# A graph layer: one tile per reordered payload, unpaced clears, earlier edge attributes and a first filter inside the place loop

### Which function is being tuned?

```python
def ssp(t):
    return jax.nn.softplus(t) - LOG2

h = jnp.maximum(_layernorm(x, axis=-1), 0.0)
g = h @ W_in2f
Wij = (ssp(edge_attr @ W_f1 + b_f1) @ W_f2 + b_f2) * edge_weight[:, None]
agg = segment_sum(g[idx_j] * Wij, idx_i, num_segments=n_atoms)   # idx_i = src, idx_j = dst
return x + ssp(agg @ W_o1 + b_o1) @ W_o2 + b_o2
```

### Which lines change?

Each of the 16 payloads gets a tile of its own (`pay_out`, in memory that the last stage uses later), and four one-hot tiles alternate instead of two; `SCRATCH` goes from chunk 30 to chunk 23 of `rows_io`. The clears follow the list of SyncE without waiting for gathers: 8 between payload stores, 10 after the read-back, then 2 per source row. Edge attributes are loaded ahead of biases and weights, and the src columns are prepared ahead of them. The payload products use banks 3 and 4, and the first filter is issued after the ninth payload. VectorE's setup work (columns, biases, bias parts, statistics) is interleaved with the place loop. Loads of x ahead of the last stage are asked in another order. `LOWS`, `CUTS` and `EARLY_GROUPS` generalise the reordering, and with these values (one cut at block 14, one early group) keep it as it was.

```diff
-PACED = 4
 CLEARS = 2
+CLEARS_FIRST = 18
...
-SCRATCH = 30
+SCRATCH = 23
+PLACES = 4
...
+X_AHEAD = 4
+XLATER = XFIRST + XEDGE + XWORK + XSPARE + 0
+XSTEP = 2
...
+        pay_out = [tile[:, k * CHUNK // 2 : (k + 1) * CHUNK // 2].bitcast(BF16) for tile in act2 for k in range(2)]
+        pay_out += [spare_sb[:, k * CHUNK // 2 : (k + 1) * CHUNK // 2].bitcast(BF16) for k in range(2 * BLOCK // CHUNK)]
+        pay_out += [scratch(CHUNK, dt=BF16) for _ in range(PART - len(pay_out))]
...
@@ sync
             load_rows(weight_rows, edge_weight, s_wts)
+            sp.wait_ge(s_init, 5)
+            by_quad = edge_attr[0:full_edges, :].rearrange("(n q i) k -> q n (i k)", q=P, i=TPC)
+            sp.dma_start(feats[:, 0:full, :], by_quad).then_inc(s_feat, 16)
...
             sp.wait_ge(s_prep, 2)
             sp.wait_ge(s_quad, 1)
...
             for n in range(PART):
                 sp.wait_ge(paid_sb, n + 1)
-                sp.dma_start(paid[n, :, :], pay_out[n % 2][0:PAY, :]).then_inc(paid_out[n % 2], 16)
-                clear(n)
-            for k in range(2):
-                sp.wait_ge(paid_out[k], 16 * (PART // 2))
+                sp.dma_start(paid[n, :, :], pay_out[n][0:PAY, :]).then_inc(paid_out, 16)
+                if n % 2:
+                    clear(n // 2)
+            sp.wait_ge(paid_out, 16 * PART)
...
-            def paced_clear(n):
-                sp.wait_ge(gathered[n % GROUP], (n // GROUP + 1) * (16 * TPC))
-                clear(n)
...
-            for n in range(PART, 3 * GROUP):
-                paced_clear(n)
-            for n in range(GROUP, 2 * GROUP):
-                next_src(n)
-                paced_clear(n + 2 * GROUP)
-            for n in range(2 * GROUP, 4 * GROUP):
-                next_src(n)
-                first = PACED * GROUP + (n - 2 * GROUP) * CLEARS
+            for zb in range(PART // 2, CLEARS_FIRST):
+                clear(zb)
+            for n in range(GROUP, NATURAL - 1):
+                next_src(n)
+                first = CLEARS_FIRST + (n - GROUP) * CLEARS
                 for zb in range(first, min(first + CLEARS, ZBLOCKS)):
                     clear(zb)
...
-            for m in range(XFIRST, XFIRST + len(x_more)):
-                load_x(m, m)
-            rows_left = list(range(XFIRST + len(x_more), XSLOTS))
+            waiting = list(range(XFIRST, XSLOTS))
...
+            for _ in range(X_AHEAD):
+                fill_next()
...
+                if waiting and (waiting[0] < XLATER or m % XSTEP == 1):
+                    fill_next()
...
@@ scalar
             def evac_paid(n):
                 act.wait_ge(paid_ps, n + 1)
-                if n >= 2:
-                    act.wait_ge(paid_out[n % 2], 16 * (n // 2))
-                act.activation(pay_out[n % 2][0:PAY, :], bank[n % 2][0:PAY, :], ACT.Copy).then_inc(paid_sb, 1)
+                act.activation(pay_out[n][0:PAY, :], bank[3 + n % 2][0:PAY, :], ACT.Copy).then_inc(paid_sb, 1)
...
-            for n in range(PART):
+            for n in range(PART // 2):
                 evac_paid(n)
...
             exp_1(0, first=True)
+            for n in range(PART // 2, PART):
+                evac_paid(n)
...
@@ tensor
                 mm.then_inc(paid_ps, 1)
+                if n == PART // 2:
+                    pe.wait_ge(s_par, 16 * 11)
+                    pe.wait_ge(s_init, 14)
+                    pe.wait_ge(s_prep, 5)
+                    transpose_feats(0)
+                    filter_1(0, first=True)
             pe.wait_ge(paid_sb, PART)
-            pe.wait_ge(s_par, 16 * 11)
-            pe.wait_ge(s_init, 14)
             pe.wait_ge(s_prep, 6)
-            transpose_feats(0)
-            filter_1(0, first=True)
             step(0, first=True)
...
@@ vector
             find_places()
-            for k in range(2):
-                take_part(k)
+            set_columns()
             for n in range(PART):
                 set_places(n)
-                if n % 2 and n // 2 < GROUP:
-                    stats_of(n // 2, n // 2, 0)
+                if n < 2:
+                    take_part(n)
+                elif n == 2:
+                    add_biases()
+                elif n == 3:
+                    split_rows(b2_rows, b2_parts)
+                elif n % 2 == 0 and n // 2 - 2 < GROUP - 1:
+                    stats_of(n // 2 - 2, n // 2 - 2, 0)
+            stats_of(GROUP - 1, GROUP - 1, 0)
             for part in range(NEWTON + 1):
                 finish_stats(0, part)
+            find_needed()
```

More of the change, by code:

```diff
@@ L37 @@
 DUMP = ZBLOCKS * ZROWS
-PACED = 4
 CLEARS = 2
-assert PACED * GROUP < ZBLOCKS <= (PACED + 2 * CLEARS) * GROUP
+CLEARS_FIRST = 18
 ROWS = 1024
@@ L52 @@
 PTILES = PART * TPC
[L53 to L56, removed]
+LOWS = (14,)
+CUTS = len(LOWS)
+CUT_CHUNKS = [NATURAL + (k + 1) * PART // TPC for k in range(CUTS)]
+EARLY_GROUPS = 1
 FIELDS = RBF + 3
@@ L76 @@
 HGROUP = 2 * BGROUP
-assert PART % TPC == 0 and 3 * FIELDS <= PAY <= ONE and LOW_BLOCKS % ASLOTS == 0 and LOW_BLOCKS == BGROUP
+EARLY = EARLY_GROUPS * BGROUP - 2
+assert PART % TPC == 0 and 3 * FIELDS <= PAY <= ONE and CUTS < TPC
 assert STATS_STEPS < GROUP - 1 and 2 * STATS_STEPS >= GROUP
@@ L157, in gnn_layer @@
         pay = scratch(PTILES * PAY, dt=BF16).rearrange("p (t f) -> p t f", f=PAY)
-        place = [scratch(TPC * CHUNK, dt=BF16).rearrange("p (i c) -> p i c", i=TPC) for _ in range(2)]
-        pay_out = [scratch(CHUNK, dt=BF16) for _ in range(2)]
+        place = [scratch(TPC * CHUNK, dt=BF16).rearrange("p (i c) -> p i c", i=TPC) for _ in range(PLACES)]
         met = scratch(9 * P, PTILES, BF16)
@@ L163, in gnn_layer @@
         iota_c = scratch(CHUNK)
-        is_low = scratch(PTILES, dt=BF16)
+        is_low = scratch(CUTS * PTILES, dt=BF16)
         tri = scratch(P, dt=BF16)
-        below = scratch(PTILES)
-        cum = scratch(PTILES)
-        pos = scratch(PTILES)
+        below = scratch(CUTS * PTILES)
+        cum = scratch(CUTS * PTILES)
+        pos = scratch((CUTS + 1) * PTILES)
         lin = scratch(TPC)
-        lows = scratch(PART)
+        lows = scratch(CUTS * PART)
         def fields_at(k):
@@ L191, in gnn_layer @@
         bo2_parts = sb("bo2_parts", [P, TPC, D], BF16)
-        needed = sb("needed", [P, 1], I32)
+        needed = sb("needed", [P, CUTS], I32)
         w2 = sb("w2", [P, D])
@@ L248, in gnn_layer @@
         paid_sb = sem("paid_sb")
-        paid_out = [sem(f"paid_out{k}") for k in range(2)]
+        paid_out = sem("paid_out")
         s_met = sem("s_met")
@@ L328, in _ @@
             load_rows(weight_rows, edge_weight, s_wts)
+            sp.wait_ge(s_init, 5)
+            by_quad = edge_attr[0:full_edges, :].rearrange("(n q i) k -> q n (i k)", q=P, i=TPC)
+            sp.dma_start(feats[:, 0:full, :], by_quad).then_inc(s_feat, 16)
+            sp.dma_start(feats[0 : TAIL // TPC, full, :], edge_attr[full_edges:EDGES, :].rearrange("(q i) k -> q (i k)", i=TPC)).then_inc(s_feat, 16)
             sp.wait_ge(s_prep, 2)
@@ L334, in _ @@
                 sp.dma_start(tile[:, :], v[:, :]).then_inc(s_par, 16)
-            sp.wait_ge(s_init, 5)
             for i in range(TPC):
@@ L340, in _ @@
                 sp.dma_start(w1_parts[k * RBF : (k + 1) * RBF, :], w_f1[:, :]).then_inc(s_par, 16)
-            by_quad = edge_attr[0:full_edges, :].rearrange("(n q i) k -> q n (i k)", q=P, i=TPC)
-            sp.dma_start(feats[:, 0:full, :], by_quad).then_inc(s_feat, 16)
-            sp.dma_start(feats[0 : TAIL // TPC, full, :], edge_attr[full_edges:EDGES, :].rearrange("(q i) k -> q (i k)", i=TPC)).then_inc(s_feat, 16)
             sp.wait_ge(s_prep, 4)
@@ L399, in _ @@
             sp.wait_ge(s_moved, 16)
-            for n in range(4 * GROUP, CHUNKS):
+            for n in range(NATURAL - 1, CHUNKS):
                 next_src(n)
@@ L424, in _, with fill_next @@
             sp.wait_ge(sum_ps, CHUNKS)
-            for m in range(XFIRST, XFIRST + len(x_more)):
-                load_x(m, m)
-            rows_left = list(range(XFIRST + len(x_more), XSLOTS))
+            waiting = list(range(XFIRST, XSLOTS))
+            def fill_next():
+                m = waiting.pop(0)
+                if m < XFIRST + len(x_more):
+                    load_x(m, m)
+                else:
+                    load_x_over_rows(m, m - len(x_more))
+            for _ in range(X_AHEAD):
+                fill_next()
             def store(m):
@@ L447, in refill, with low_final @@
                     late += 1
+            def low_final(k):
+                low_done = sp.value_load(needed[0:1, k : k + 1], min_val=16 * CUT_CHUNKS[k], max_val=16 * CHUNKS)
+                for j in range(TPC):
+                    sp.wait_ge(scattered[j], low_done)
             def more_agg(upto):
@@ L451, in more_agg @@
                 while asked < min(upto, BLOCKS):
+                    if asked in LOWS:
+                        k = LOWS.index(asked) + 1
+                        if k < CUTS:
+                            low_final(k)
```

(120 more changed lines are left out.)

### Where does the old version spend its time?

One profiled execution on the slowest core, in us unless ns is written; L12 is line 12 of the kernel. 1 busy time (PEld: TensorE's weight loads), 2 busy tenths in 40 slices (PEclk: granted clock), 3 DMA queues, 4 the chain that ended last, 5 costly groups with the idle time before them and its releaser, 6 DMA issues.

```text
span 940.1 us, 17472 instructions
## 1 busy us (share of the span) xinstructions
PE 726.0 (77%) x5277; PEld 633.7 (67%) x5331; DVE 636.7 (68%) x2043; ACT 520.8 (55%) x988; POOL 701.6 (75%) x492
## 2 busy tenths in 40 slices
PE   1344899997998998988999926912988888888885
PEld 1112788886887887876777716912977777888885
DVE  5864777776776867767866623810977777777776
ACT  0312566553554564554665505811977777878784
POOL 7777777777738888888887887678999996555540
PEclk9965999998998999998999977965999999999998
DMA  5699687786754544554559589997999999999997
GB/s 161 207 388 390 216 294 249 296 316 251 298 180 59 70 63 53 84 79 66 79 74 334 100 247 349 340 360 195 366 418 419 420 419 420 419 420 420 418 420 302
DMA packets 102003, 250.56 MB, mean 267 GB/s; under 512 B 19226, under 2 KB 48361, under 8 KB 95678
## 3 DMA queue, kind: packets, MB, share of 16 engines
q1 hardware_dynamic: 67454, 224.34, 62.2%
q0 software_dynamic: 34496, 25.72, 18.0%
HBM read 132.80 MB, written 117.20 MB: 266 GB/s over the span
## 4 chain that ended last, share of the span: by engine, by line
DMA 35%; PE 33%; ACT 10%; issue 8%; DVE 5%; POOL 5%; SPq 2%; ACTq 1%; DVEq 0%; POOLq 0%
DMA agg_in_sb<-agg 20%; PE bank L690 11%; DMA agg<-rows_io,agg_idx 10%; PE bank L739 5%; POOL agg L525 5%; PE bank L727 5%; DMA paid<-rows_io 4%; PE bank L677 3%; ACT work_sb L602 3%; PE bank L826 3%; ACT work_sb L576 2%; ACT work_sb L580 2%; PE bank L716 2%; PE ps_mask L690 2%; PE bank L683 1%
## 5 line engine op out<-in xcount | busy, mean ns | idle before, releaser
L525 POOL DMA_INDIRECT agg<-rows_io,agg_idx x196 | 304.6, 1554 | 85.1 <-issue 53.4
L513 POOL DMA_INDIRECT rows_io<-in_x_dram,dst_idx x196 | 193.0, 985 | 61.3 <-issue 59.4
L1156 DVE SCALAR_TENSOR_TENSOR act<-act,bank 128x512 f32<-128x512 f32 x196 | 134.8, 688 | 132.1 <-ACT act L653 127.6
L648 ACT ACTIVATE act<-bank,ln 128x512 f32<-128x512 f32 x196 | 134.9, 688 | 126.2 <-PE bank L826 122.7
L826 PE MATMUL bank<-ident,agg_in_sb 128*128 128x128 f32 x784 | 122.2, 280 | 101.5 <-DMA agg_in_sb<-agg 101.5
L826 PEld LDWEIGHTS bank<-ident,agg_in_sb 128*128 128x128 f32 x784 | 91.7, 143 | 111.0 <-issue 66.4
L690 PE MATMUL bank<-wo,act 128*128 128x128 f32 x1176 | 156.5, 276 | 1.5 <-DVE act L1156 1.2
L536 POOL TENSOR_TENSOR rows_io<-rows_io,bo_rows 128x1024 f32<-128x1024 f32 x52 | 121.9, 2400 | 44.1 <-DMA rows_io<-in_x_dram 41.9
L690 PEld LDWEIGHTS bank<-wo,act 128*128 128x128 f32 x1176 | 145.5, 193 | 1.2 <-issue 0.4
L653 ACT ACTIVATE act<-act,half 128x512 f32<-128x512 f32 x196 | 139.5, 712 | 0.0
L716 PE MATMUL bank<-work_sb 128*128 128x512 f32 (+3 forms) x392 | 118.6, 446 | 0.4 <-DVE work_sb L1015 0.4
(11 more groups left out here) (159 smaller groups left out, 1174.9 us busy)
## 6 DMA issues: line engine op xcount, KB each, us to landing
agg<-agg_in_sb SPq DMA_DIRECT2D x49, 1024.0 KB
agg_in_sb<-agg SPq DMA_DIRECT2D x98, 512.0 KB, 15.0
rows_io<-in_x_dram SPq DMA_DIRECT2D x64, 512.0 KB, 14.6
out_dram<-rows_io SPq DMA_DIRECT2D x64, 512.0 KB, 14.3
edge_sb<-src_padded SPq DMA_DIRECT2D x49, 256.0 KB, 3.6
edge_sb<-in_x_dram SPq DMA_DIRECT2D x21, 512.0 KB, 13.5
out_dram<-edge_sb SPq DMA_DIRECT2D x20, 512.0 KB, 13.1
work_sb<-in_x_dram SPq DMA_DIRECT2D x10, 512.0 KB, 14.3
```

Of the source, the lines that this page charges most:

```text
L513: gp.indirect_dma_start(rows_io[:, t * D : (t + 1) * D], None, x[:, :], bass.IndirectOffsetOnAxis(dst_idx[:, t : t + 1], 0)).then_inc(gath ...
L525: gp.indirect_dma_start(agg[:, :], bass.IndirectOffsetOnAxis(agg_idx[:, t : t + 1], 0), rows_io[:, t * D : (t + 1) * D], None, compute_op= ...
L648: act.activation(act2[u % RING][:, :], ps_z2[u % RING][:, :], ACT.Exp, bias=ln2[:, :]).then_inc(exp2, 1)
L1156: dve.scalar_tensor_tensor(act2[k][:, :], act2[k][:, :], LOG_CAP, ps_z2[k][:, :], ALU.min, ALU.max).then_inc(act2_sb, 1)
```

### What were the times without the change?

| what | before |
|---|---|
| time, median of 3 runs | 944.41 us |
| the profiled execution's own time | 941.95 us |
| its span in the profile | 940.1 us |
| TensorE busy | 726.0 us (77%) |
| GpSimd busy | 701.6 us (75%) |
| VectorE busy | 636.7 us (68%) |
| ScalarE busy | 520.8 us (55%) |
| bytes moved, mean rate | 250.56 MB, 267 GB/s |
| 196 gathers (L513): busy, idle ahead of them | 193.0 us, 61.3 us |
| 196 scatters (L525): busy, idle ahead of them | 304.6 us, 85.1 us |

### What happened to the run time?

The kernel now needs 1.6% less time.

The changed kernel takes 929.18 us (median of 4 runs, 927.79 to 931.56) against 944.7 us (4 runs, 943.9 to 945.1): a ratio of 0.9839, 95% interval 0.9815 to 0.9863, 15.5 us faster.

What follows compares the result with a forecast made beforehand. The prediction took GpSimd's gathers and scatters to finish the edge stage, with full transfers behind them. From 944.4 us, 17 us for the earlier first scatter gave 927, and 1 us for spread loads gave 926 us, range 914 to 935.

Steps and rivals of the forecast that it cites:

- The stores leave the place loop, VectorE sets its length, and the edge stage starts near 65 us.: Place loop: sixteen payload tiles and earlier edge attributes remove the stores, so the edge loop starts some 27 us earlier.
- The earlier edge stage alone is off the path; what counts is that the clears come early.: End of edge stage: GpSimd, not TensorE, finishes it, so only clears issued earlier, without waiting for gathers, save time.
- The last clear is issued by about 220 us and the first scatter starts near 255 us, so 17 us go.: Between gathers and scatters: the first scatter directly follows the last gather, taking 17 us off its 272.30 us start.
- The scatters keep their pace and their waits.: Scatter stage on GpSimd: still one scatter every 1.86 us, with waits for transfers (1.19 us at 503.73) unchanged.
- The slower rival: Scatter stage: x loads some 27 us earlier cost 25 us over 30 chunks, near 952 us; slower given 0.05.
- The tail moves forward whole.: Last stage, behind the last scatter: same bytes and rate, transfers full at 407 GB/s, so it only starts earlier.
- One us more for loads of x that are spread.: Loads of x ahead of the last stage: spreading them was taken to save 1 us more.

### Why was the prediction right, and where its steps missed?

The main cause is the start of GpSimd's first scatter. Before, it waited 14.27 us for the last of 49 clears; after, it follows the last gather at once, at 260.02 instead of 272.30 us. From there GpSimd needs 377 to 380 us for 196 scatters, and the last stage 290 to 291 us behind them, in the profiles of both kernels. A run of the changed kernel with nothing but its first scatter held until 276.69 us, 16.7 us later, took 946.87 us against 929.18, 17.7 us more, and against 945.64 of the kernel before: with the start held, the gain is gone. Between its profile and that of the kernel before, the start is 4.4 us later and the span 4.4 us longer; the medians are only 1.2 us apart, and so some 3 us of the gain are not accounted for by these starts.

- *The stores leave the place loop, VectorE sets its length, and the edge stage starts near 65 us.* This held: the first centring of rows starts at 62.98 us, 28.8 us earlier, the payload copies wait for products of TensorE instead of stores, and TensorE's loads of weights for these products waited 15.2 us for VectorE between 28 and 64 us.
- *The earlier edge stage alone is off the path; what counts is that the clears come early.* Half of this held. With the first scatter held, the edge stage ran 28 us early and the time was no better than before. But the prediction took the earlier stage alone for worth nothing, and it is worth at least as much as the unpaced clears: with the pacing of the clears put back in the changed kernel the time stayed at 928.79 us, since the clears are issued along with source rows, these along with the steps, and so the last clear was issued at 243.58 us, ahead of the last gather. With the unpaced clears alone, in the kernel before, the time was 932.74 us. The two parts overlap; each removes the same wait, of which the clears alone left 1.99 us. What the rest of the change, the earlier stage above all, adds to the clears is 4.0 us (932.74 - 928.79).
- *The last clear is issued by about 220 us and the first scatter starts near 255 us, so 17 us go.* The clear was right (224.41 us); the size of the term was not. 12.3 us went. The rows of before already bound it: the last gather starts at 257.09 us, is 0.94 us long and is followed by 0.30 us, so with the gathers where they were no scatter could start ahead of 258.3 us, and at most 14.0 us could go. The gathers themselves ended 1.7 us later than before (258.77 against 257.09).
- *The scatters keep their pace and their waits.* This held: 1.86 us from one to the next, and 17.2 us of waits for transfers against 16.5 before. The Trainium skill, page Perfetto Trace Analysis, section Summary: the profiler window per engine type, says that the record of a DMA issued by GpSimd ends when its descriptors are written, with the movement of the data hidden; the trace agrees, the last scatter's record being 1.55 us long and the chain giving it 3.26 us until it releases the next piece.
- *The slower rival, loads of x that come earlier and hold the scatters.* It did not come about. The scatter stage is 379.1 us against 377.4, 1.7 us longer in these two profiles, or 7.74 us a chunk against 7.70; the forecast's 8.3 us a chunk for 30 chunks came from no row. Beside the loads of x, from 598 to 623 us, a chunk took 8.0 us, as it did in the kernel before from 609 to 633 us. In the changed kernel scatters waited up to 1.5 us at a time for one another's data from 470 to 535 us, where the transfer engines' share was 0.75, and up to 2.1 us from 535 to 590 us, at 0.99; from 260 to 470 us, at 0.52, they did not. The Trainium skill, page DMA: Bandwidth & Descriptors, section Issuing engines are not separate DMA queues, says that transfers issued from sync, scalar and gpsimd run on the same 16 engines and interleave; these shares are in line with it.
- *The tail moves forward whole.* This held: 290.4 us before, 290.6 after, at 407 and 406 GB/s in the stretch from 725 us on.
- *One us more for loads of x that are spread.* No row stood behind this term, and nothing of it was found: with the old order of these loads put back in the changed kernel the time was 928.86 us against 929.18.

Forecast were 18 us, 926 us; measured are 15.5 us and 929.18 us. That the sum came so near is partly luck: its largest term was 4.7 us too large (17 us against 12.3), and some 3 us whose place no profile shows made up for part of it. The spans of the two profiled executions differ by 10.4 us only. Of this, 12.3 us are the first scatter, less 1.7 in the scatter stage and 0.2 in the tail. The profiled execution of before, 941.95 us, lies 2.75 us below its median and that of after, 931.56 us, 2.4 us above its own; together 5.1 us, which is the gap between 10.4 and 15.5. So the two profiles account for the 12.3 us, and where the other 3.2 us of the medians arise stays open. Runs of the kernel before spread by 6.5 us on one chip (941.24 to 947.72); what makes single executions differ was not tried.

### What carries over to other kernels?

When an engine with a fixed queue of work (here 196 gathers and 196 scatters on GpSimd) bounds the stage, look for the one wait in the middle of its queue. Here 16.7 us held at that place cost 17.7 us at the end. No more than the wait itself can go. Bound such a term by the row of the last instruction ahead of the wait, not by when the thing waited for is ready. Before crediting one part of a change, ask whether another part already takes the same wait away: here two did; the unpaced clears alone gave 12.9 us, and all the rest of the change without them 16.9 us.

### What did the runs show of the hardware that was not expected?

Transfer engines that were full did not slow the issue of gathers much. Busy times by stretch, before and then after, from 100 to 130 us:

```profile
core 0: us, PE busy (x) PEld busy (x) DVE busy (x) ACT busy (x) POOL busy (x), PEclk, DMA share, GB/s
100.00:130.00 30.00, 26.94 (x192) 23.04 (x193) 24.42 (x110) 17.73 (x43) 22.69 (x25) 1.00 0.71 251
```

```profile
100.00:130.00 30.00, 28.48 (x203) 24.20 (x202) 22.68 (x107) 17.92 (x43) 22.66 (x24) 1.00 1.02 403
```

With the clears unpaced the share of the transfer engines rises from 0.71 to 1.02 and the rate from 251 to 403 GB/s, while GpSimd issues 24 gathers instead of 25. The gathered rows land later: in the changed kernel the profile gives a median of 7.1 us from the issue of a gather to its landing from 100 to 160 us, at a share of 1.01, and 3.8 us from 225 to 258 us, at 0.37. VectorE's statistics of later chunks waited for gathered rows four times there, 12.1 us in all, and never in the kernel before. The unpaced clears alone do not bring these waits: in the kernel before with only its clears unpaced there was one, of 0.40 us, and with the pacing put back in the changed kernel there were three, 11.3 us in all. They come with the edge stage that starts 28 us earlier and so runs closer behind the gathers. One of them in VectorE's timeline of the changed kernel:

```profile
86.32 0.87 DVE L943 BATCH_NORM_STATS2 stats<-rows_io 128x6 f32<-128x128 f32 x4 [4.44 <-DMA rows_io<-in_x_dram,dst_idx]
```
